# All batches routed together on 32 partitions, with lists of rows for the heavy layer

## What was changed

The logits are transposed to 32 partitions, one for each tile, and an iteration becomes one VectorE instruction with a running sum (over 128 elements) and one matmul with a matrix that adds within each batch. The light layer goes in pieces between the iterations: chunk 0 before the routing, one chunk beside each block (chunks 1 to 4), and chunks 5 to 7 among the steps that choose the rows. The logits are copied to all partitions by transfers through memory. GpSimd compares 22 of the 32 tiles (the first seven beside the first attention or right behind it) and VectorE 10, in halves. For the chosen rows a list of row numbers per batch is made with one-hot rows and matmuls; two indirect transfers of 128 rows per batch fetch the normed rows, and two bring the results into a cleared copy of x's shape, which one plain transfer per batch loads again; VectorE multiplies it by the gate of each row and adds it. The heavy layer of the fourth batch runs on TensorE behind the first projections of the second attention. Of the diff:

```diff
+        POOL_TILES = 22
         ROUTE_BLOCKS = [12, 12, 12, 14]
+        assert sum(ROUTE_BLOCKS) == ROUTE_ITERS
+        COUNT_AT = {(0, 4): [8], (0, 5): [9], (0, 10): [10], (0, 11): [11, 22, 23],
+                    (1, 4): [12], (1, 5): [24], (1, 10): [13], (1, 11): [14, 15, 25],
+                    (2, 4): [16], (2, 5): [26, 27], (2, 10): [17], (2, 11): [18, 19, 28],
+                    (3, 4): [29], (3, 5): [20], (3, 10): [30], (3, 11): [31], (3, 12): [21]}
+        iters_before = [sum(ROUTE_BLOCKS[:n]) for n in range(5)]
+        route_sum, route_best = DB[0:TILES, 0:1], DB[0:TILES, 8:16]
...
+            def list_logits(b):
+                sp.wait_ge(logit_ready, 2 * b + 2)
+                sp.dma_start(logit_list[b], logit[:, 8 * b:8 * b + 8]).then_inc(listed, 16)
+                sp.wait_ge(listed, 16 * (b + 1))
+                if b == 2:
+                    sp.wait_ge(S[0]["pv"], 2 * CHUNKS)
+                sp.dma_start(logit_rows[b], logit_list[b].rearrange("p t -> (p t)").partition_broadcast(P)).then_inc(rows_in[b], 16)
+            def load_heavy(b):
+                sp.wait_ge(scattered[b], 32)
+                sp.dma_start(normed[:, 8 * b:8 * b + 8, :], by_tile(rows_back, 8 * b, 8)).then_inc(gathered, 16)
+                sp.wait_ge(gathered, 16 * (b + 1))
...
+            def compare(first, last):
+                for n in range(first, last):
+                    if n % 8 == 0:
+                        pool.wait_ge(rows_in[n // 8], 16)
+                    if n == 5:
+                        pool.wait_ge(S[0]["hT_ps"], CHUNKS)
+                    if n >= 7:
+                        pool.wait_ge(counted, n - 6)
+                    pool.tensor_scalar(larger16[n % 7], logit_rows[n // 8], logit[:, n:n + 1], None, ALU.is_lt).then_inc(compared, 1)
+            def gather(b):
+                pool.wait_ge(row_of_ready, b + 1)
+                pool.wait_ge(rows_saved, 16 * CHUNKS)
+                if b >= 2:
+                    pool.wait_ge(heavy_T, b - 1)
+                for j in range(2):
+                    pool.indirect_dma_start(picked[b % 2][:, j, :], None, rows_norm,
+                                            bass.IndirectOffsetOnAxis(ap=row_of[:, b, j:j + 1], axis=0),
+                                            bounds_check=BATCH * TOKENS - 1, oob_is_err=False).then_inc(picked_in[b % 2], 16)
+            def scatter(b):
+                pool.wait_ge(heavy_done, 2 * b + 1)
+                if b == 0:
+                    pool.wait_ge(zeroed, 64)
+                else:
+                    pool.wait_ge(scattered[b - 1], 32)
+                for j in range(2):
+                    if j:
+                        pool.wait_ge(heavy_done, 2 * b + 2)
+                        pool.wait_ge(scattered[b], 16)
+                    pool.indirect_dma_start(rows_back,
+                                            bass.IndirectOffsetOnAxis(ap=row_of[:, b, j:j + 1], axis=0),
+                                            heavy_y[b % 2][:, j, :], None, bounds_check=BATCH * TOKENS - 1,
+                                            oob_is_err=False).then_inc(scattered[b], 16)
+            def route_and_heavy():
+                compare(7, POOL_TILES)
+                gather(0)
+                gather(1)
+                gather(2)
+                scatter(0)
+                gather(3)
+                row_rstd(S[1], 1)
+                scatter(1)
                 row_rstd(S[1], 2)
+                scatter(2)
                 row_rstd(S[1], 3)
+                scatter(3)
...
+                act.preload_act_table_set("gelu_and_others")
+                light_evac(0)
+                light_gelu(0)
+                light_evac(1)
+                act.preload_act_table_set("natural_log_exp_and_others")
+                route_exp(0)
                 for n in range(len(ROUTE_BLOCKS)):
                     act.preload_act_table_set("gelu_and_others")
+                    light_gelu(n + 1)
+                    light_evac(n + 2)
+                    act.preload_act_table_set("natural_log_exp_and_others")
+                    route_log(n)
                     if n + 1 < len(ROUTE_BLOCKS):
+                        route_exp(n + 1)
+                route_score()
+                act.preload_act_table_set("gelu_and_others")
+                for n in (5, 6, 7):
+                    light_gelu(n)
+                    if n < 7:
+                        light_evac(n + 1)
+                for b in range(BATCH - 1):
+                    heavy_gelu(b)
+                act.wait_ge(heavy_T, BATCH)
                 normalize(S[1], 0)
...
-            def route_iteration(sums):
-                dve.wait_ge(sum_ready, sums)
-                step.did(dve.tensor_tensor(by_batch(capped[:, :]), by_batch(exps[:, 0:TILES]), spread(DB[:, 0:BATCH]), ALU.min))
-                step.settle()
-                dve.tensor_reduce(part_sum[:, :], by_batch(capped[:, :]), AX_X, ALU.add).then_inc(part_ready, 1)
...
+            def iterate(i):
+                if i in iters_before:
+                    dve.wait_ge(exps_ready, iters_before.index(i) + 1)
+                    last = exps[:, P:P + 1]
+                else:
+                    dve.wait_ge(sum_ready, i)
+                    last = route_sum
+                dve.scalar_tensor_tensor(out=capped[:, :], in0=exps[:, 0:P], scalar=last, in1=eighth[:, :],
+                                         op0=ALU.min, op1=ALU.mult, accum_out=part_sum[:, :]).then_inc(part_ready, 1)
+            def relevel(n):
+                dve.wait_ge(log_ready, n + 1)
+                step.did(dve.tensor_scalar(log_sum[:, :], log_sum[:, :], LOG_SHIFT * math.log(2.0), ROUTE_EPS, ALU.add, ALU.mult))
+                step.settle()
+                step.did(dve.tensor_tensor(minus_a[:, :], log_sum[:, :], level[:, :], ALU.add))
+                step.settle()
+                if n + 1 < len(ROUTE_BLOCKS):
+                    exp_args()
+            def compare(k, half):
+                tile, cols = POOL_TILES + k, slice(512 * half, 512 * half + 512)
+                if half == 0:
+                    dve.wait_ge(rows_in[tile // 8], 16)
+                    if k >= 6:
+                        dve.wait_ge(counted_dve, k - 5)
+                dve.tensor_scalar(larger_dve[k % 6][:, cols], logit_rows[tile // 8][:, cols], logit[:, tile:tile + 1], None,
+                                  ALU.is_lt).then_inc(compared_dve, 1)
...
+            def pick_rows(b):
+                for n in range(8 * b, 8 * b + 8):
+                    if n >= 4:
+                        dve.wait_ge(hot_used, n - 3)
+                    dve.tensor_scalar(hot16[n % 4], slots16, slot_of[:, n:n + 1], None, ALU.is_equal).then_inc(hot_ready, 1)
+                dve.wait_ge(hot_used, 8 * (b + 1))
+                step.did(dve.tensor_copy(slot_parts[:, :, :], route_rows[b]))
+                step.settle()
+                step.did(dve.scalar_tensor_tensor(out=slot_row[:, :], in0=slot_parts[:, :, 0], scalar=float(P), in1=slot_parts[:, :, 1],
+                                                  op0=ALU.mult, op1=ALU.add))
+                step.settle()
+                dve.tensor_copy(row_of[:, b, :], slot_row[:, :]).then_inc(row_of_ready, 1)
...
+            def light_and_route():
+                route_begin()
+                for t in range(CHUNK_TILES):
+                    light_to_x(0, t)
                 for n, iters in enumerate(ROUTE_BLOCKS):
+                    for j in range(iters):
+                        iterate(iters_before[n] + j)
+                        half = 6 * n + j - 1
+                        if 1 <= j < 7 and half < 2 * (TILES - POOL_TILES):
+                            compare(half // 2, half % 2)
+                        if 8 <= j < 12:
+                            light_to_x(n + 1, j - 8)
+                    relevel(n)
+            def heavy_layer():
+                pick_limit()
+                pick_flags()
+                pick_ties()
+                pick_taken()
+                pick_slots()
+                pick_rows(0)
+                pick_rows(1)
+                for t in range(CHUNK_TILES):
+                    light_to_x(5, t)
+                pick_rows(2)
+                for t in range(CHUNK_TILES):
+                    light_to_x(6, t)
+                pick_rows(3)
+                heavy_evac(0)
+                for t in range(CHUNK_TILES):
+                    light_to_x(7, t)
+                heavy_evac(1)
+                heavy_rows_out(0)
+                heavy_evac(2)
+                add_heavy(0)
+                row_stats_of(S[1], 0, 0, step)
+                heavy_rows_out(1)
+                heavy_evac(3)
+                add_heavy(1)
+                row_stats_of(S[1], 4, 1, step)
+                heavy_rows_out(2)
...
+            def sum_parts(i):
+                pe.wait_ge(part_ready, i + 1)
+                pe.matmul(route_sum, batch_sum[0:TILES, :], part_sum[:, :], start=True, stop=True,
```

(214 more changed lines are left out.)

687 lines of the change are left out of this document (264 added, 423 removed).

## The program it belongs to

```python
def ffn(x, gamma, w1, b1, w2, b2):
    h = rms_norm(x, gamma)
    h = jax.nn.gelu(h @ w1 + b1, approximate=False)
    return h @ w2 + b2
def coor_descent_route(x, routing_token, num_tokens):
    s = jnp.einsum('bnd,d->bn', x, routing_token)
    constant = EPS * jnp.log(jnp.asarray(K_ROUTE, dtype=s.dtype))
    b0 = -jax.nn.relu(s)
    a0 = jnp.zeros((s.shape[0], 1), dtype=s.dtype)
    def step(carry, _):
        a_prev, b = carry
        a = constant - EPS * jax.nn.logsumexp((s + b) / EPS, axis=-1, keepdims=True)
        b = -jax.nn.relu(s + a)
        return ((a, b), None)
    (a, b), _ = jax.lax.scan(step, (a0, b0), None, length=N_ITERS)   # 50
    scores = jnp.exp((s + a + b) / EPS)
    sel_scores, sel_idx = jax.lax.top_k(scores, num_tokens)          # 256
    sel_scores = sel_scores + jax.lax.stop_gradient(1.0 - sel_scores)
    return (sel_scores, sel_idx)
light_out = ffn(x, ... 256 -> 128 -> 256 ...)
sel_scores, sel_idx = coor_descent_route(x, routing_token, NUM_HEAVY)
routed = x[batch_range, sel_idx]
routed_out = ffn(routed, ... 256 -> 1024 -> 256 ...) * sel_scores[..., None]
heavy_out = jnp.zeros_like(x).at[batch_range, sel_idx].set(routed_out)
return light_out + heavy_out
...
x = x + tanh(g_xattn[0]) * L0_xattn(layernorm(x), ctx)
x = x + tanh(g_ffn[0]) * L0_ffn(layernorm(x))
x = x + tanh(g_xattn[1]) * L1_xattn(layernorm(x), ctx)
x = x + tanh(g_ffn[1]) * L1_ffn(layernorm(x))
```

## The kernel as it stood

| | before |
|---|---|
| time, median of 3 runs | 853.3 us (853.23 to 860.4) |
| time of the profiled execution | 852.73 us |
| its span | 850.9 us, mean granted clock 0.872 |
| TensorE (PE) matmuls busy | 639.4 us (75%) |
| VectorE (DVE) busy | 522.4 us (61%) |
| ScalarE (ACT) busy | 422.0 us (50%) |
| GpSimd (POOL) busy | 341.6 us (40%) |
| chain that ended last, by engine | PE 42%, issue 20%, POOL 19%, DVE 11%, ACT 5% |

### One profiled run, no edit

One profiled execution on the slowest core, in us unless ns is written; L12 is line 12 of the kernel. 1 busy time (PEld: TensorE's weight loads), 2 busy tenths in 40 slices (PEclk: granted clock), 3 DMA queues, 4 the chain that ended last, 5 costly groups with the idle time before them and its releaser, 6 DMA issues.

```text
span 850.9 us, 12278 instructions
## 1 busy us (share of the span) xinstructions
PE 639.4 (75%) x3658; PEld 366.7 (43%) x3660; DVE 522.4 (61%) x1692; ACT 422.0 (50%) x919; POOL 341.6 (40%) x411
## 2 busy tenths in 40 slices
PE   5589999984898826978679999985775676676662
PEld 3234444353676615767323444344433333333331
DVE  3536787666445520033333676565389999999993
ACT  3466665332424312223456677542675565666652
POOL 2111321132455637764070232222035555656654
PEclk9789999896759966999867999997979898989995
DMA  9500000000000002110000000000000010010101
GB/s 296 209 2 1 2 2 1 1 1 0 1 1 1 1 11 51 51 39 25 13 13 1 1 2 1 1 1 0 0 1 0 0 50 0 0 50 0 49 0 49
DMA packets 15525, 19.73 MB, mean 23 GB/s; under 512 B 2246, under 2 KB 13938, under 8 KB 15222
## 3 DMA queue, kind: packets, MB, share of 16 engines
q1 hardware_dynamic: 11524, 16.14, 5.6%
q0 software_dynamic: 3072, 2.13, 0.9%
q10 hardware_dynamic: 882, 0.89, 0.3%
HBM read 15.96 MB, written 9.45 MB: 30 GB/s over the span
## 4 chain that ended last, share of the span: by engine, by line
PE 42%; issue 20%; POOL 19%; DVE 11%; ACT 5%; POOLq 1%; DMA 1%; ACTq 0%; SPq 0%; DVEq 0%
PE bank L1295 7%; POOL arena L473 5%; PE bank L1338 4%; DVE max L858 4%; PE bank L1375 3%; PE bank L1355 3%; POOL rows_in L420 3%; PE bank L1357 3%; POOL x L466 3%; POOL arena L480 3%; PE bank L1449 2%; PE bank L1529 2%; PE bank L1421 2%; PE bank L1289 2%; PE bank L1537 2%
## 5 line engine op out<-in xcount | busy, mean ns | idle before, releaser
L858 DVE TENSOR_REDUCE max<-bank 128x8 bf16<-128x512 f32 x128 | 79.4, 682 | 97.9 <-PE bank L1310 73.3
L1150 DVE MAX8 arena<-arena 128x8 f32<-128x256 f32 x256 | 95.1, 411 | 12.7 <-ACT arena L734 8.6
L1154 DVE MATCH_REPLACE8 arena<-arena 128x256 f32<-128x256 f32 x256 | 102.7, 405 | 0.0
L1295 PE MATMUL bank<-arena,kvqo 128*128 128x512 f32 x128 | 68.3, 665 | 11.9 <-ACT arena L560 11.8
L473 POOL TENSOR_TENSOR arena<-arena 128x512 f32<-128x512 f32 x32 | 40.7, 1271 | 90.6 <-ACT arena L752 90.6
L1375 PE MATMUL bank<-kvqo,arena 128*128 128x256 f32 x256 | 66.0, 388 | 4.2 <-DVE arena L868 4.2
L371 POOL TENSOR_SCALAR var_eps<-mean_var 128x4 f32<-128x4 f32 x16 | 4.3, 269 | 160.3 <-DVE mean_var L848 157.8
L407 POOL TENSOR_SCALAR arena<-big,logit 128x1024 bf16<-128x1024 f32 x16 | 48.4, 3041 | 47.7 <-ACT big L620 45.4
L1629 PE MATMUL bank<-gate_all,arena 128*128 128x256 f32 x128 | 48.4, 515 | 22.9 <-ACT arena L745 22.9
L1616 PE MATMUL bank<-gate_all,arena 128*128 128x256 f32 x128 | 37.7, 419 | 22.1 <-ACT arena L758 21.5
L1338 PE MATMUL bank<-qT,k_diag 32*128 32x512 f32 x256 | 50.8, 695 | 2.3 <-DVE max L858 1.7
(11 more groups left out here) (225 smaller groups left out, 1490.7 us busy)
## 6 DMA issues: line engine op xcount, KB each, us to landing
out<-x SPq DMA_DIRECT2D x4, 1024.0 KB, 4.4
x<-in_x SPq DMA_DIRECT2D x1, 3072.0 KB, 20.9
heavy_w<-in_heavy_w SPq DMA_DIRECT2D x1, 2048.0 KB, 11.6
arena<-rows_in SPq DMA_DIRECT2D x4, 257.0 KB, 2.8
x<-in_x SPq DMA_DIRECT2D x2, 512.0 KB, 8.3
kvqo<-in_kvqo SPq DMA_DIRECT2D x2, 512.0 KB, 7.9
kvqo<-in_kvqo SPq DMA_DIRECT2D x1, 1024.0 KB, 13.6
rows_out<-arena SPq DMA_DIRECT2D x4, 256.0 KB, 2.1
```

Of the source, the lines that this page charges most:

```text
L858: dve.tensor_reduce(max16[:, :, slot0:slot0 + 2], quad[i][:, :].rearrange("p (t h k) -> p t h k", t=CHUNK_TILES, h=2), AX_X, ALU.max).then ...
L1150: dve.max(top8[:, r, br, :], cols).then_inc(top_step, 1)
L1154: dve.match_replace(cols, top8[:, r, br, :], cols, FOUND).then_inc(top_step, 1)
L1295: mm = pe.matmul(front[m][:, :], Wq[l][:, k, m * P:(m + 1) * P], hT[:, k, :], start=(k == 0), stop=(k == KH - 1))
```

## Forecast, written ahead of the run

Bounds: TensorE in the routing, a chain of small steps and transfers while rows are chosen, TensorE again in the heavy layer. Sum: 4 - 13 + 32 = 23 us won, 853 to 830 us; range 806 to 852 us in 8 of 10 cases.

## Measured

Change in run time: +1.5%.

The changed kernel takes 868.37 us (median of 16 runs, 857.83 to 872.71); the kernel before takes 857.22 us in the median of its 16 runs beside them. The ratio is 1.0146, 95% interval 1.0101 to 1.0191: slower by about 1.5%. The ratio is taken from the fast runs of either kernel alone, so it is not that of the two medians (1.013). The profiled execution took 870.72 us (span 868.9 us), 18 us more than the one shown of before; the medians are 11 us apart.

A forecast was written before the change was run, and what follows sets the result against it.

The forecast's parts named there:

- 4 from the routing: Routing: each block carries one light chunk instead of two and no spreading of logits; it ends only some 4 us earlier.
- minus 13 for the choosing of the rows: Choosing of rows: 25 us become about 38 us, as TensorE's in-order light pieces delay the chain of small steps; 13 us lost.
- 32 from the heavy layer and the start of the second attention: Heavy layer to first attention chunk: without 64 indirect issues, 123 us become about 91 us; 32 us won.
- a block of iterations: Routing: one block was put at 17 to 18 us at full clock and up to 25 us at half.
- The rival of the prediction: Routing and choosing: TensorE keeps the low clock, light pieces between iterations cost double; 865 us; slower by over 1%: 0.11.
- thinner work: Reason given for the slower end: thinner work keeps TensorE's clock low through routing and choosing, as at 0.60 in choosing.
- two scatters in a row: Start of the second attention: part of the slower end of 865 us, two successive scatters hold it up; no separate size.
- The anchor: Heavy layer before the change: four batches take 77 us, then 46 us lead to the first attention chunk, 123 us together.
- the batches would run back to back: Heavy layer: without 64 indirect issues the batches run nearly back to back, about 17 us each.

## Looking back

### Why the prediction was wrong

The prediction said 830 us, 806 to 852, as a gain of 23 us: 4 from the routing, minus 13 for the choosing of the rows, 32 from the heavy layer and the start of the second attention. Measured: 868.37 against 857.22 us, slower by 1.5%.

**The main cause: the counting of the ranks, which the sum left out.** The step that failed is the one on the routing, "each block now carries one light chunk instead of two and no spreading of logits". It put the end of the routing 4 us earlier, and measured in the two profiles it comes 31.7 us later. The step counted what leaves TensorE and gave no term to what the counting becomes. Before, a tile's count was eight matmuls that stream one column each, 11.3 us of TensorE for 32 tiles. After, it is eight matmuls that stream 128 columns each, taken from every eighth bf16 value, and the 256 matmuls hold TensorE for 61.35 us. With the logits listed tile by tile, so that the same matmuls read neighbouring values and nothing else differs but that list's layout and the transfer that writes it, they take 19.29 us, and the kernel takes 808.17 us where the kernel before took 859.58 us on the same chip. That is 60 us below the changed kernel, and shows the cause. The prediction put a block of iterations at 17 to 18 us at full clock and up to 25 us at half: the four blocks of the changed kernel last 24 us each in the mean, and 14 us with neighbouring values, so with the counting cheap even the lower figure was too high.

**How 42 us of longer matmuls cost 60 us.** They stand on the chain: TensorE takes them in order between two iterations, VectorE waits for the next sum, and in the changed kernel TensorE is busy for 98.8 of 99 us of the routing. And they go with the low clock: it is 0.56 in the routing of the changed kernel and 0.91 with neighbouring values. The light layer's matmuls take 71.8 us of TensorE (26.4 hidden, 31.9 output, 13.5 transposes, from 200 to 360 us of the span) at the one and 50.7 us (17.1, 24.0, 9.6) at the other. These two, 42 and 21 us, make 63 us, of which some are given back as waits for VectorE (6.5 us in the four blocks with neighbouring values, 0.2 us in the changed kernel); the spans of the two profiles differ by 58 us. Why the clock fell to half is not shown.

**The rival of the prediction was right in its time and only half right in its reason.** It said that TensorE keeps the low clock through the routing, that every light piece costs double, and 865 us. In the routing the clock and the doubled pieces (2.07 us for a hidden piece, 1.12 at full clock) came. But the reason named, thinner work, is not what makes the kernel slow: with seven of eight counting matmuls left out the work is thinner still and the clock in the routing 0.67, and that one run took 814.44 us. It also had the low clock last while the rows are chosen, and two scatters in a row hold up the second attention. Neither came: the rows were chosen at a clock of 0.85, and the first scores of the second attention wait 0.58 us, for VectorE and not for a scatter. That its 865 us lies near 868.37 us is therefore luck in good part.

**Choosing the rows: sized too high.** Forecast 13 us lost, measured 0.9 us (26.1 us before, 27.0 after, from the last logarithm to the first heavy matmul). The error was to add TensorE's light pieces to the chain of small steps. Most of them fit where TensorE had waited, 17 us in a row before for the first rows of the heavy layer, whose eight transfers GpSimd issued from 310.3 to 320.5 us. The lists need two transfers per batch in place of these eight, and TensorE is now busy for 25.3 of the 27 us.

**Heavy layer and start of the attention: right in its direction, too large by 19 us.** Forecast 32 us, measured 13.0 to the first attention chunk. The anchor was misread: the piece of the chain of waits at 449 us was taken for the first chunk's scores, and they start at 423.9 us in the timeline of before, so the stretch had 97 us and not 123. Timeline of TensorE, first scores, before and after:

```profile
423.93 1.45 PE L1338 MATMUL bank<-qT,k_diag 32*128 32x512 f32 x7
```

```profile
443.43 1.14 PE L1416 MATMUL bank<-qT,k_diag 32*128 32x512 f32 x8 [0.58 <-DVE arena L1116]
```

That the batches would run back to back, at about 17 us each, came true: it is 14.87 us from batch to batch instead of 19.45. Of the difference, 2.7 us had been idle time of TensorE within the third batch and ahead of the fourth, and 1.8 us go with the clock (the 32 matmuls at the head of a batch took 8.86 us at 0.81 and take 7.07 us at 1.00). Behind the first projections, where the change puts the fourth batch, it is worth nothing that can be measured: with the batch put back behind the third the kernel took 867.86 us.

**What the rest of the change is worth.** With the counting read from neighbouring values the same change makes the kernel faster by 5.9% (0.941, interval 0.935 to 0.947). The structure that the prediction argued for works; one operand's layout turned it round.

**Eight microseconds ahead of the routing.** TensorE's last key and value matmuls before the routing start at 204.3 us instead of 196.2. No run tested this, but the two profiles place most of it. Some 2.6 us are one stretch of the first attention that ran at a clock of 0.78 instead of 1.00, which also happened with neighbouring values but not in two of the other runs. Another 2.4 us are a wait of TensorE for VectorE at 185.6 us that the kernel before does not have: VectorE's steps ahead of it take longer beside GpSimd's early compares (below). About 1.6 us more go with a clock of 0.63 right behind that wait.

### What to carry to other kernels

List every matmul that a change puts between two dependent steps, also the cheap-looking ones, and price it by its own operand: its columns, their spacing in memory, and the clock of that stretch. When a tensor is reordered for one reader (here a transfer in the order that is contiguous in memory), look at what the next reader's spacing becomes. Here TensorE was busy without a break at half clock, and some of its work streamed slowly; that is worth looking for before such a stretch is taken to hold too much work.

### What the runs showed of the hardware

**Spaced moving values took about the same time at either clock.** Packed, a matmul of 128 columns of bf16 takes 0.106 us near half clock (16 from 239.09 to 240.79 us, granted clock 0.56, with the logits listed tile by tile) and 0.058 us at full clock (eight from 265.27 to 265.73 us, from start to start). Spaced by 16 bytes they take 0.231 us at half clock (24 in 5.54 us, granted clock 0.50). In the changed kernel the eight of one tile take 1.90 us at a granted clock of 1.00 (239.02 to 240.92 us) and 1.91 us at 0.50 (273.92 to 275.83 us). With one of eight matmuls kept, at a granted clock of 1.00 from 257 to 259 us, two spaced ones end 0.22 us after one:

```profile
257.21 0.39 PE L1517 MATMUL bank<-larger,consts 128*32 128x128 bf16 x1
...
257.87 0.61 PE L1517 MATMUL bank<-arena,consts 128*32 128x128 bf16 x2
```

So the clock hardly matters to them: they take nearly four times the packed time at full clock, a little over twice at half. The Trainium skill's page "Advanced Engine Details and Errata", section "SBUF Cachelines", says that memory is read in lines of 16 bytes and that an access pattern that goes to another line with each access is penalised. The runs agree: with 2 bytes of spacing instead of 16 the 256 matmuls take 19.29 us instead of 61.35 us. No other spacing was run, so that 16 bytes is the length that matters is not shown here.

**The granted clock followed neither the amount of counting nor the busy share.** In the routing it was 0.56 with eight spaced matmuls per tile (TensorE busy for 98.8 of 99 us), 0.67 with one spaced matmul (54.9 of 64 us), 0.91 with eight packed ones (50.4 of 57 us) and 1.00 with sixteen packed ones (56.3 of 58 us). The kernels took 868.37, 814.44 (one run), 808.17 and 811.04 us.

**VectorE's subtractions take twice as long beside GpSimd's compare.** The four instructions that make a chunk's normed rows took 1.38 us before; where GpSimd compares at the same time they take 2.94 us:

```profile
174.70 1.38 DVE L913 TENSOR_SCALAR normed<-x,route_mv,row_scale 128x256 f32<-128x256 f32 x4 [1.67 <-POOL row_norm L398]
```

```profile
178.64 2.94 DVE L949 TENSOR_SCALAR normed<-x,route_mv,row_scale 128x256 f32<-128x256 f32 x4 [1.66 <-POOL row_norm L418]
```

The Trainium skill's page "SBUF — State Buffer", section "Who interferes with whom", names this instruction of VectorE among those that can take the port pair that GpSimd shares, for the whole instruction, with the other engine blocked. The trace agrees only in part. The delay does stand in single instructions: in the chunk that starts at 192.83 us, the first and the last of the four take 1.20 and 1.18 us, and the two between them about 0.4 us, as all 32 did before. But one compare of GpSimd lasts from 192.77 to 195.62 us, beside all four, and none of them is held for its whole length. No run here changed that compare alone.
